# A linear recurrence scan spread from 64 to 128 partitions, with a lane shuffle between its halves

### What does this kernel compute?

```python
h = _rmsnorm(x, norm_w)
v = (h @ W_v.T).reshape(B, T, H, M)
gate_logits = (h @ W_a.T).reshape(B, T, H, M, M + 1)
gates = jax.nn.softmax(gate_logits, axis=-1)
a0 = gates[..., 0]
A = gates[..., 1:]
...
def step(state, inp):
    At, ut = inp
    new = jnp.einsum('bhij,bhj->bhi', At, state) + ut     # ut = a0 * v
    return (new, new)
```

### What was edited?

Each chain now lies on two partitions that are 16 apart: each holds 8 of the 16 rows (136 gate elements of a step instead of 272) and a whole copy of the state, its own half first. After product and sum, a third instruction, a stream shuffle, swaps the 8 new values between the two partitions. To keep one order of the columns on each partition, the projection weights are laid out anew (second-half rows have their columns turned by 8), and the layouts in DRAM and the output weights follow; runs of contiguous bytes in the gate store and in the results' transfers are half as long. The fold on GpSimd is gone: VectorE sums whole rows of 17 in four instructions a tile, where it summed rows of 8 in two. The slots of `between` and the program orders of GpSimd, ScalarE and TensorE are rearranged; the expert, router and norm work itself is the same. Cut to its core:

```diff
-    ROW = M * M1
-    BH = B * H
+    HALF = M // 2
+    ROW = HALF * M1
+    NR = 2 * H
...
     QR = HI // NQ
-    STEP_INCS = 2
+    STEP_INCS = 3
...
     x_t = x.rearrange("b (n t) d -> n b t d", t=TS)
     out_t = out.rearrange("b (n t) d -> n b t d", t=TS)
-    gate_dram = nc.dram_tensor("gate_dram", [TILES, B, H, TS, ROW], F32, kind="Internal").ap()
-    y_dram = nc.dram_tensor("y_dram", [TILES, B, H, TS, M], F32, kind="Internal").ap()
+    gate_dram = nc.dram_tensor("gate_dram", [TILES, B // 2, NR, 2, TS, ROW], F32, kind="Internal").ap()
+    y_dram = nc.dram_tensor("y_dram", [TILES, B // 2, NR, 2, TS, HALF], F32, kind="Internal").ap()
     with ExitStack() as ctx:
         def sb(name, shape):
...
         zs = sb("zs", [P, TILES, HI])
         rz = sb("rz", [P, TILES, HI])
-        gates = sb("gates", [BH, CS, ROW])
-        ys = sb("ys", [BH, TILES, TS, M])
-        prod = sb("prod", [BH, ROW])
+        gates = sb("gates", [P, CS, ROW])
+        ys = sb("ys", [P, TILES, TS, HALF])
+        prod = sb("prod", [P, ROW])
         yt_tok = sb("yt_tok", [P, TILES, HI])
         yt = sb("yt", [P, N])
...
-        state = ps[0:BH, 5, 0:TS * M1].rearrange("p (t k) -> p t k", k=M1)
+        state = ps[:, 5, 0:TS * M1].rearrange("p (t k) -> p t k", k=M1)
...
-        def wl_dst(j0, n):
-            v = wl[:, 0:NG].rearrange("p (r j) -> p j r", j=M1)
-            return v[:, j0:j0 + n, :]
-
-        def wl_src(bank, n):
-            return ps[:, bank, 0:n * P].rearrange("p (j r) -> p j r", j=n)
+        def wl_dst(f, j0, n):
+            if f == 1 and j0 > 0:
+                j0 = j0 + HALF if j0 <= HALF else j0 - HALF
+            v = wl[:, f * HI // 2 * M1:(f + 1) * HI // 2 * M1].rearrange("p (h i j) -> p j h i", i=HALF, j=M1)
+            return v[:, j0:j0 + n, :, :]
+
+        def by_half(v):
+
+            return v.rearrange("p (h f i) -> p f h i", f=2, i=HALF)
+
+        def wl_src(f, bank, n):
+            return ps[:, bank, 0:n * P].rearrange("p (j h f i) -> p f j h i", j=n, f=2, i=HALF)[:, f]
         @block.sync
...
-                sp.dma_start(wo_rows[:, :], w_out).then_inc(in_small, 16)
+                for f in range(2):
+                    sp.dma_start(wo_rows[:, f * HI // 2:(f + 1) * HI // 2].rearrange("d (h i) -> d h i", i=HALF),
+                                 w_out.rearrange("d (h f i) -> f d h i", f=2, i=HALF)[f]).then_inc(in_small, 16)
...
-                    sp.dma_start(gate_dram[j, b].rearrange("r t e -> t r e"),
+                    sp.dma_start(gate_dram[j, b // 2, :, b % 2].rearrange("r t e -> t r e"),
                                  ex[b * TS:(b + 1) * TS, j, :].rearrange("p (r e) -> p r e", e=ROW)
...
                 sp.dma_start(gates[:, j * TS:(j + 1) * TS, :].rearrange("p t e -> p (t e)"),
-                             gate_dram[j].rearrange("b h t e -> (b h) (t e)")).then_inc(g_ld[j].sem, 16)
+                             gate_dram[j].rearrange("q r b t e -> (q r b) (t e)")).then_inc(g_ld[j].sem, 16)
...
-                sp.dma_start(y_dram[j].rearrange("b h t i -> (b h) t i"), ys[:, j, :, :]).then_inc(y_st[j].sem, 16)
+                sp.dma_start(y_dram[j].rearrange("q r b t i -> (q r b) t i"), ys[:, j, :, :]).then_inc(y_st[j].sem, 16)
...
-                    sp.dma_start(yt_tok[b * TS:(b + 1) * TS, j, :].rearrange("t (h i) -> t h i", h=H),
-                                 y_dram[j, b].rearrange("h t i -> t h i")).then_inc(y_ld[j].sem, 16)
+                    sp.dma_start(yt_tok[b * TS:(b + 1) * TS, j, :].rearrange("t (r i) -> t r i", r=NR),
+                                 y_dram[j, b // 2, :, b % 2].rearrange("r t i -> t r i")).then_inc(y_ld[j].sem, 16)
...
-            def fold_row(e, j):
-                pool.wait_ge(exp_ok.sem, exp_ok.at(e, j + 1))
-                if not is_first(e):
-                    pool.wait_ge(zs_ok.sem, zs_ok.at(e - 1, 2 * (j + 1)))
-                v = ex[:, j, :].rearrange("p (r k) -> p r k", k=M1)
-                nc.gpsimd.tensor_tensor(fold[:, j, :, :], v[:, :, 1:1 + M // 2], v[:, :, 1 + M // 2:M1], ALU.add
-                                        ).then_inc(half_ok.sem, 1)
-                pool.wait_ge(half_ok.sem, half_ok.at(e, j + 1))
-                nc.gpsimd.tensor_tensor(fold[:, j, :, 0], fold[:, j, :, 0], v[:, :, 0], ALU.add).then_inc(fold_ok.sem, 1)
-
             def gate_value(e, j):
-                pool.wait_ge(zs_ok.sem, zs_ok.at(e, 2 * (j + 1)))
+                pool.wait_ge(zs_ok.sem, zs_ok.at(e, 4 * (j + 1)))
                 v = ex[:, j, :].rearrange("p (r k) -> p r k", k=M1)
                 nc.gpsimd.tensor_tensor(v[:, :, 0], v[:, :, 0], vv[:, j, :], ALU.mult).then_inc(rv_ok.sem, 1)
...
-                if o is not None:
-                    finish(o)
-                if e is not None:
-                    fold_row(e, 0)
                 if a is not None:
                     pool.wait_ge(mv1_ok.sem, mv1_ok.at(a, TILES))
                     inv_sqrt(mv1[:, :, 1], eps_mean, ve1, rs1, ve1_ok, rs1_ok, a)
                 if m is not None:
                     clamp_up(m, 0)
-                if e is not None:
-                    fold_row(e, 1)
-                    gate_value(e, 0)
+                if o is not None:
+                    finish(o)
                 if a is not None:
                     first_h(a)
+                if e is not None:
+                    gate_value(e, 0)
                 if m is not None:
                     clamp_up(m, 1)
                 if e is not None:
                     norm_gates(e, 0, 0)
                     norm_gates(e, 0, 1)
                 if m is not None:
+                    accumulate(m, 0)
                     clamp_up(m, 2)
                 if e is not None:
...
-                        nc.vector.tensor_scalar(wl_dst(*WA_GROUPS[n - 1]), wl_src(n, 4), nws[:, 0:1], None,
-                                                ALU.mult).then_inc(w_ev_dve, 1)
+                        for f in range(2):
+                            last = nc.vector.tensor_scalar(wl_dst(f, *WA_GROUPS[n - 1]), wl_src(f, n, 4), nws[:, 0:1],
...
-                dve.wait_ge(fold_ok.sem, fold_ok.at(e, j + 1))
-                rows = slice(half * HI // 2, (half + 1) * HI // 2)
-                nc.vector.tensor_reduce(zs[:, j, rows], fold[:, j, rows, :], AX_X, ALU.add).then_inc(zs_ok.sem, 1)
+                dve.wait_ge(exp_ok.sem, exp_ok.at(e, j + 1))
+                rows = slice(half * HI // 4, (half + 1) * HI // 4)
+                nc.vector.tensor_reduce(zs[:, j, rows], ex[:, j, :].rearrange("p (r k) -> p r k", k=M1)[:, rows, :], AX_X, ALU.add).then_inc(zs_ok.sem, 1)
             def row_inverse(e, j):
-                dve.wait_ge(zs_ok.sem, zs_ok.at(e, 2 * (j + 1)))
+                dve.wait_ge(zs_ok.sem, zs_ok.at(e, 4 * (j + 1)))
                 if not is_first(e):
                     dve.wait_ge(norm_ok.sem, norm_ok.at(e - 1, 2 * j + 2))
                 nc.vector.reciprocal(rz[:, j, :], zs[:, j, :]).then_inc(rz_ok.sem, 1)
...
-                    state[:, (t - 1) % TS, :].unsqueeze(1).broadcast_to([BH, M, M1]), ALU.mult).then_inc(scan.sem, 1)
+                    state[:, (t - 1) % TS, :].unsqueeze(1).broadcast_to([P, HALF, M1]), ALU.mult).then_inc(scan.sem, 1)
             def scan_sums(s, t):
                 dve.wait_ge(scan.sem, scan.at(s, STEP_INCS * t + 1))
-                nc.vector.tensor_reduce(state[:, t % TS, 1:M1], prod[:, :].rearrange("p (i k) -> p i k", k=M1),
+                nc.vector.tensor_reduce(state[:, t % TS, 1:1 + HALF], prod[:, :].rearrange("p (i k) -> p i k", k=M1),
                                         AX_X, ALU.add).then_inc(scan.sem, 1)
+
+            def scan_swap(s, t):
+
+                dve.wait_ge(scan.sem, scan.at(s, STEP_INCS * t + 2))
+                nc.vector.stream_shuffle(state[:, t % TS, 1 + HALF:M1], state[:, t % TS, 1:1 + HALF], OTHER_HALF
+                                         ).then_inc(scan.sem, 1)
             def scan_out(s, j):
                 if not is_first(s):
                     dve.wait_ge(y_st[j].sem, y_st[j].at(s, 0))
-                dve.wait_ge(scan.sem, scan.at(s, STEP_INCS * TS * (j + 1)))
-                nc.vector.tensor_copy(ys[:, j, :, :], state[0:BH, :, 1:M1]).then_inc(ys_ok.sem, 1)
+                dve.wait_ge(scan.sem, scan.at(s, STEP_INCS * (TS * (j + 1) - 1) + 2))
+                nc.vector.tensor_copy(ys[:, j, :, :], state[:, :, 1:1 + HALF]).then_inc(ys_ok.sem, 1)
             def router_ranks(p, n):
...
+                    if a is not None:
+                        mean_term(mv1, rs1, rs1_ok, nm1, nm1_ok, a)
+                elif u == 14:
                     if e is not None:
                         row_sum(e, 0, 0)
-                elif u == 18:
-                    if a is not None:
-                        mean_term(mv1, rs1, rs1_ok, nm1, nm1_ok, a)
+                elif u == 15:
+                    if e is not None:
+                        row_sum(e, 0, 1)
+                elif u == 16:
```

(211 more changed lines are left out.)

11 lines of the change are left out of this document (4 added, 7 removed).

### Where does the old version spend its time?

How to read it: one execution, slowest core, us unless ns; L and a number is a source line. 1 busy time by engine, 2 the same in 40 slices (tenths; PEclk the granted TensorE clock), 3 DMA queues, 4 the chain that set the end, 5 groups by cost and what they waited for, 6 DMA issues and landing times.

```text
span 812.3 us, 11543 instructions
## 1 busy us (share of the span) xinstructions
PE 603.2 (74%) x2826; PEld 452.2 (56%) x2826; DVE 703.9 (87%) x1831; ACT 543.7 (67%) x1269; POOL 663.7 (82%) x699
## 2 busy tenths in 40 slices
PE   5675144686969787778878697977787785877886
PEld 3242022464747566566656475755666574756775
DVE  4468999998999999999999999999999999989331
ACT  3664142767776768677777778686777676657785
POOL 2896686888999899999999998999899899725454
PEclk9986665998989899998999998999889998979999
DMA  8055756553745536454737365454546473730000
GB/s 250 14 109 134 156 108 131 113 128 76 163 84 115 122 83 136 95 117 87 161 75 167 80 132 116 97 128 82 124 85 145 87 154 69 172 69 7 14 7 8
DMA packets 90660, 85.29 MB, mean 105 GB/s; under 512 B 42920, under 2 KB 87264, under 8 KB 88416
## 3 DMA queue, kind: packets, MB, share of 16 engines
q1 hardware_dynamic: 90592, 84.55, 48.5%
HBM read 44.66 MB, written 39.85 MB: 104 GB/s over the span
## 4 chain that ended last, share of the span: by engine, by line
DVE 37%; POOL 34%; PE 10%; issue 10%; ACT 4%; DMA 2%; SPq 1%; POOLq 0%; DVEq 0%; ACTq 0%
DVE prod L848 11%; DVE ps L856 11%; POOL fold L400 7%; DVE nmax L826 6%; POOL ex L416 5%; POOL yacc L458 4%; POOL up L463 4%; PE ps L1164 4%; DVE act_t L922 4%; PE ps L1177 4%; POOL lg L423 3%; POOL fold L403 2%; POOL gy L469 1%; DVE zs L833 1%; POOL h L448 1%
## 5 line engine op out<-in xcount | busy, mean ns | idle before, releaser
L1164 PE MATMUL ps<-h2t,wgu 128*128 128x256 f32 x1024 | 258.9, 397 | 4.0 <-ACT up L622 3.7
L1164 PEld LDWEIGHTS ps<-h2t,wgu 128*128 128x128 f32 x1024 | 197.0, 199 | 58.5 <-issue 26.3
L856 DVE TENSOR_REDUCE ps<-prod 64x16 f32<-64x272 f32 x512 | 219.7, 429 | 9.3
L848 DVE TENSOR_TENSOR prod<-gates,ps 64x272 f32<-64x272 f32 x512 | 215.3, 420 | 14.3 <-DMA gates<-gate_dram 8.6
L1151 PE MATMUL ps<-wl,ht 128*128 128x512 f32 (+1 forms) x320 | 174.4, 650 | 52.7 <-ACT lg L605 49.3
L1177 PE MATMUL ps<-wd,act_t 128*128 128x128 f32 x1024 | 154.9, 300 | 44.2 <-DVE act_t L922 44.2
L1177 PEld LDWEIGHTS ps<-wd,act_t 128*128 128x128 f32 x1024 | 145.7, 213 | 58.4 <-DVE act_t L922 53.5
L423 POOL TENSOR_TENSOR lg<-lg,nmax 128x1088 f32<-128x1088 f32 x64 | 130.2, 2038 | 10.2 <-DVE nmax L826 9.3
L416 POOL TENSOR_TENSOR ex<-ex,rz 128x1088 f32<-128x1088 f32 x64 | 129.2, 2038 | 6.4 <-DVE rz L839 5.2
L622 ACT ACTIVATE up<-ps,bgu 128x256 f32<-128x256 f32 x256 | 107.9, 480 | 36.1 <-PE ps L1164 35.9
L605 ACT ACTIVATE lg<-ps,rms 128x512 f32<-128x512 f32 x128 | 86.4, 689 | 58.3 <-PE ps L1151 53.4
(11 more groups left out here) (122 smaller groups left out, 600.9 us busy)
## 6 DMA issues: line engine op xcount, KB each, us to landing
gate_dram<-ex SPq DMA_DIRECT2D x256, 136.0 KB, 3.1
gates<-gate_dram SPq DMA_DIRECT2D x32, 1088.0 KB, 8.1
yt_tok<-y_dram SPq DMA_DIRECT2D x256, 8.0 KB, 5.8
xg<-in_L_attn_x_dram SPq DMA_DIRECT2D x32, 64.0 KB
y_dram<-ys SPq DMA_DIRECT2D x32, 64.0 KB, 2.0
out_dram<-res_out SPq DMA_DIRECT2D x32, 64.0 KB
wa_rows<-in_L_attn_W_a_dram SPq DMA_DIRECT2D x1, 1088.0 KB, 5.5
dn_rows<-in_L_ffn_down_proj_dram SPq DMA_DIRECT2D x1, 1024.0 KB, 12.0
```

The lines of the kernel that those rows point to most:

```text
L848: nc.vector.tensor_tensor(prod[:, :].rearrange("p (i k) -> p i k", k=M1), gates[:, t, :].rearrange("p (i k) -> p i k", k=M1), state[:, (t ...
L856: nc.vector.tensor_reduce(state[:, t % TS, 1:M1], prod[:, :].rearrange("p (i k) -> p i k", k=M1), AX_X, ALU.add).then_inc(scan.sem, 1)
L1164: last = nc.tensor.matmul(gu_ps(m, k, which)[:, q * N:(q + 1) * N], wgu[:, k, rows + q * P:rows + (q + 1) * P], h2t[:, m % 2, :], start=Tr ...
```

### What were the times without the change?

| what | value |
|---|---|
| time, median of 3 | 814.98 us (814.72 to 816.76) |
| profiled execution, its own time | 814.07 us |
| span of its trace | 812.3 us |
| busy share: VectorE (DVE), GpSimd (POOL), TensorE (PE), ScalarE (ACT) | 87%, 82%, 74%, 67% |
| DVE and POOL busy in 400 to 500 us | 96.29 us, 93.16 us |
| DMA share of 16 engines' span, packets | 48.5%, 90592 (main queue) |
| first and last copy of the scan's results out of PSUM | 83.8 us, 753.1 us |

### Faster or slower?

The kernel now needs 2.7% less time.

The kernel takes 791.98 us (median of 4, 785.2 to 795.4) against 814.85 us before on the same runs: a ratio of 0.9728, 95% interval 0.9678 to 0.9777, so 22.9 us faster. The profiled execution took 789.0 us, its trace spans 787.3 us, 25.0 us less than that of before.

A forecast was written before the change was run, and what follows sets the result against it. VectorE was taken to bound the steady passes. Its own work (16 us less) and removed waits for GpSimd (14.9 us and part of 8.9), against a few microseconds of setup, made about 20 us less: 795 us, range 774 to 822.

The forecast's parts named there:

- the price of VectorE's work: In VectorE's passes: product and sum save 8.6 us a pass, shuffles return 6.4, row sums add about 2.6.
- hidden gaps: In VectorE's scan: a third hand-over a step gives more places where a small instruction costs nothing, about 0.6 us.
- the strongest way to the other side: In the scan: shuffle with hand-over costs 0.30 us, not 0.20, adding 51 us, making 846 us; slower overall had chance 0.28.
- The step that failed: the sum: Over the whole kernel: VectorE's 16 us and the removed waits, against a few microseconds of setup, make about 20 us less.
- waits on the fold: On VectorE: GpSimd losing the fold removes all 14.9 us of these waits.
- 8.9 us on the clamps: On VectorE: GpSimd's relief removes part of these 8.9 us of waits.
- where the waits went: On VectorE: GpSimd's relief removes 14.9 us of waits on the fold and part of 8.9 us on the clamps.
- the filling: Setup for weights copied in halves: costs a few microseconds more.

### Why the prediction came out right, and which step of it did not hold

**The main cause.** Two engines were full at the same time, VectorE 95.3% and GpSimd 92.8% of the stretch from 200 to 600 us, and the change takes work off both: the halved scan frees VectorE, and the room so made takes the row sums that GpSimd had prepared by folding. Neither half pays much alone. With the scan alone the kernel took 805.29 us, 6.4 us less, as GpSimd stayed 93.3% busy and the chain became its own (53%); with the sums moved (in the new orders) and the old scan it took 837.28 us, 25.6 us more, as VectorE rose to 97.0% busy. Both together, with the program orders fitted to them, took 791.98 us against 814.85; in the old orders both together took 805.93 us against 811.69 beside it. That GpSimd's work held the scan alone was shown by cutting its fold from 1024 to 256 elements with all other instructions and orders left as they were: 776.68 us, 28.6 us less than the scan alone (six of eight partial sums of a row, left out, are filled once at the start; the kernel does not return the block's result, and only its time counts).

**Right: the price of VectorE's work.** The forecast had product and sum of 136 elements at 0.29 us each from a line through two rows; they took 287 and 298 ns. The shuffle was priced at 0.16 us plus a hand-over of 0.04; it took 169 ns, and 0.20 us from its start to the next product. Row sums were priced at 0.70 us and took 0.709. From busy time in the middle of the passes times the length of a pass (41.1 us before, 37.8 with the scan alone, 40.3 with the sums as well in the old orders, 39.8 in the change), the scan saved 3.4 us a pass where 2.8 was forecast (2.2 and 0.6 for hidden gaps), the sums cost 2.5 where 2.6 was forecast, and another 0.5 went with the new orders: 1.4 in all.

**Right: the strongest way to the other side did not happen.** It was that the shuffle, loading its lane list each time, would cost 0.30 us. It does load the list each time, 512 times, but the load takes 14 ns, and the gap between sum and shuffle, load included, is 0.05 us where the step's other gaps are 0.03 to 0.04. The Trainium skill, "Vector Engine (DVE) Microarchitecture Reference", section 3.8 "The reshape front-end and per-opcode configuration", says that the lanes of a shuffle are selected by bytes that a separate load instruction has written before, and that these persist until the next load. The 512 loads of 14 ns in the trace agree with the first; that one load would be enough was not tried.

**The step that failed: the sum.** The forecast took VectorE as the bound and GpSimd as a source of some waits, so that its terms add: 16 us from VectorE's work (1 us a pass), 14.9 us of waits on the fold and part of 8.9 us on the clamps, 20 us together. Its own pieces for VectorE (8.6 and 0.6 us a pass less, 6.4 and 2.6 more) make 0.2 us a pass, 3 us in all, not 16. With 3 us the parts come to about 20, with 16 to about 30. That 795 us was forecast and 791.98 measured is therefore in good part luck: VectorE's busy time over the span fell by 25.9 us, and the waits gave nothing back.

Nor do the parts add. By such a sum the scan alone would have given some 2.8 us a pass, about 45 us, and it gave 6.4; the sums would have taken some 40 us of that back, and with the old orders they took nothing (805.29 us with the fold, 805.93 with the sums on VectorE). What the runs put in its place is a bound that passes from one engine to the other. Busy time a pass, worked out as above for both engines, shows it:

| kernel | VectorE's relief a pass | GpSimd's | the pass is shorter by |
|---|---|---|---|
| the scan alone | 3.4 us | 0.3 us | 0.5 us |
| the scan alone, shorter fold | 3.2 us | 3.5 us | 2.1 us |
| the whole change in the old orders | 0.8 us | 5.9 us | 0.4 us |
| the whole change, idle fold, old orders | 1.0 us | 0.4 us | 0.0 us |
| the moved sums in the new orders, old scan | -2.6 us | 5.6 us | -1.9 us |
| the whole change, idle fold, new orders | 2.3 us | 0.5 us | -2.3 us |
| the change | 1.4 us | 5.8 us | 1.3 us |

In six of the seven kernels the pass follows the lesser of the two reliefs: the change gets about all of it, others less, and two some 0.2 and 0.7 us more than it. The seventh, with the idle fold in the new orders, falls far below it, as VectorE waited for work that stood behind the fold.

**Wrong: where the waits went.** The fold's 14.9 us are gone, but VectorE's idle time over the span did not fall, 108.4 us before and 109.3 after: the clamp waits fell by only 2.0 us (8.9 to 6.9), waits for the norm's inverse root on GpSimd rose from 3.3 to 7.2 and those for the projection on TensorE from 2.2 to 5.8, and 512 new gaps of 26 ns before the shuffles make 13.3. So the span's 25.0 us are the 25.9 us by which VectorE's busy time fell, 703.9 to 678.0, less the 0.9 us more of idle time.

**Not foreseen: the orders.** The forecast gave the new orders nothing. With the orders and slots of before the whole change took 805.93 us; some 14 to 16 of the 22.9 us came with the new ones. In the old ones GpSimd waited 48.5 us for row sums that stood in slots made for the fold, against 7.3 us. The opposite misfit costs as well: the fold's additions put back on GpSimd, read by nobody, took the time to 846.25 us in the new orders, where 45.6 us of VectorE's waits are for the residual that stands behind the fold, but to 816.16 us in the old ones, 10 us above the same kernel without them.

**Wrong in sign: the filling.** Setup was forecast to take a few microseconds more. The first product of the scan came at 58.1 us instead of 63.1. In the old orders it came at 63.1, 60.5 and 60.2 us in three kernels with the whole fold, at 57.1 with the shorter one, and at 55.2 us in the one without: there the fold also stood in the chain of the first chunk. In the new orders the fold put back made no difference (57.9 us).

**Left open.** The shorter fold also arrives sooner at the sums, so its 28.6 us are GpSimd's room and the shorter chain together; 24.5 us of it are in VectorE's waits for GpSimd's clamps, fold and inverse root (49.7 to 25.2 us). Which of the moves in the new orders made the 14 to 16 us was not tried, and neither the moved sums alone in the old orders nor the new orders alone were run. TensorE's granted clock in the middle stretch was 0.92 of its higher level (2.4 GHz) before and 0.97 after, as means. The kernel with the moved sums and the old scan had 0.96 there and was 25.6 us slower than before, so the clock alone does not make the gain; no run holds it fixed, and its share stays open.

### What carries over to other kernels?

Where two engines are both over nine tenths busy in the steady stretch, price a change by what each has left, not by a sum over one of them: work taken off one can merely move the bound to the other, and a change is worth about the lesser relief, here only with orders that fit it. A saving on one engine can be spent on the other's work: here the sums moved into the room just made cost next to nothing (805.29 against 805.93 us). When work moves between engines, the program orders belong to the change; a wait that turns up on the relieved engine (here 48.5 us for the sums) shows which ones no longer fit.

### What did the runs show of the hardware?

The lane shuffle of 128 x 8 elements costs 169 ns, hardly more than the small sums of 128 x 2 (158 ns before, 165 after), with 14 ns for the load of its lanes. The gates' load of 1088 KB landed in a median of 5.5 us into 128 partitions, where it had taken 8.1 us into 64, and the main queue's share of 16 engines' span fell from 48.5% to 46.3% though its packets rose from 90592 to 162160, of the same 84.55 MB. The scan alone, with the new layout, had 5.6 us, and the moved sums with the old layout 8.3, so the landing goes with the layout. This was not forecast; whether the partitions or the shorter runs of bytes do it was not tried.
